# Edge pass of a graph layer in 48 steps of 18 + 16 tiles: edge products eight tiles at a time, count pairs and table products interleaved

## The diff under test

A step has 18 dense and 16 gathered tiles, so there are 48 steps instead of 46. A step has five phases instead of nine rounds, and four of them take eight tiles of edge products into the two PSUM banks (the last one takes two tiles), for which ScalarE runs two `relu` copies each. A phase has a count pair behind the edge products, then two look pairs and a run of 2 to 14 table products, then a second count pair. ScalarE's copies of counts and of edge products alternate in the matching order. The one-hot buffers for pairs grow from two to three, those for looks from three to four, and VectorE's work is put into the five phases.

```diff
-TD, TG = 18, 18
+TD, TG = 18, 16
-U = TS // 4
+LOOKS = [0, 2, 4, 6, 8, 9]
-UNITS_G = [(0, 2), (2, 4), (6, 4), (10, 4), (14, 4)]
+UNITS_G = [(0, 4), (4, 4), (8, 4), (12, 4)]
+U = UD + UG
+PHASES = [(0, 1), (2, 3), (4, 5), (6, 7), (8,)]
+NPH = len(PHASES)
+SPREAD_AT = [0, 8, 10, 24, 38, 49]
-RL = 3
+RL = 4
+PB = 3
...
# gpsimd
-                            pool.wait_ge(strip_ready if j % 2 else z_ps, (c - 1) * U + (j // 2 + 5))
+                            if j % 2:
+                                pool.wait_ge(pair_ps, (c - 1) * NA + (j // 2 + 6))
+                            else:
+                                pool.wait_ge(strip_ready, (c - 1) * NA + (j // 2 + 5))
...
-            def edge_mlp(c, u, k):
+            def edge_mlp(c, u, p):
...
+                if not (isinstance(c, int) and c * U + PHASES[p][0] < 1):
+                    pe.wait_ge(r_ready, c * U + PHASES[p][0])
+                pairs = pairs_of(p)
                 for odd in range(2):
                     rowsof = slice(odd * ED, odd * ED + ED)
-                    nc.tensor.matmul(z_bank[:, odd * 512:odd * 512 + 2 * D], ones_bf[rowsof, :],
-                                     bias_split[rowsof, 0, 0:2 * D], start=True, stop=False)
-                for j in range(2):
+                    nc.tensor.matmul(z_bank[:, odd * 512:odd * 512 + len(pairs) * D], ones_bf[rowsof, :],
+                                     bias_split[rowsof, 0, 0:len(pairs) * D], start=True, stop=False)
+                for j, pair in enumerate(pairs):
...
+            def look(c, p):
+                first, last = LOOKS[p], LOOKS[p + 1]
+                pe.wait_ge(low_t_ready, c * UL + last)
+                if not (isinstance(c, int) and c * UL + first < 1):
+                    pe.wait_ge(s_ready, c * UL + first)
...
# tensor, one step
-                for k in range(U):
+                for p in range(NPH):
+                    last = p == NPH - 1
                     if live(c):
-                        edge_mlp(c, u, k)
+                        edge_mlp(c, u, p)
+                    if live(c - 1) and p == 1:
+                        for i in range(UG):
+                            sum_gathered(c - 1, 1 - u, i)
+                    if live(c) and last:
+                        for k in range(UD):
+                            sum_dense(c, k)
+                    if live(c) and not last:
+                        count_pair(c, u, 2 * p + 1)
                     if live(c + 1):
-                        look(c + 1, k)
-                    if c == S and k == 0:
-                        for b in range(7):
-                            spread_rows(c - 1, 1 - u, b)
-                    elif c < S and live(c - 1) and 1 <= k < 8:
-                        spread_rows(c - 1, 1 - u, k - 1)
-                    if live(c):
-                        count_pair(c, u, k)
-                    if live(c - 2) and k == 2:
+                        look(c + 1, p)
+                    if c == S and p == 0:
+                        spread_rows(c - 1, 1 - u, 0, NBLK)
+                    elif c < S and live(c - 1) and SPREAD_AT[p] < SPREAD_AT[p + 1]:
+                        spread_rows(c - 1, 1 - u, SPREAD_AT[p], SPREAD_AT[p + 1])
+                    if live(c - 2) and p == 0:
                         window_gathered(c - 2)
                         window_dense(c - 2)
-                    if live(c - 1) and k in GATHERED_ROWS:
-                        for i in GATHERED_ROWS[k]:
-                            sum_gathered(c - 1, 1 - u, i)
-                    if live(c - 1) and k == 6:
+                    if live(c - 1) and last:
                         turn(c - 1)
-                    if live(c) and k in DENSE_ROWS:
-                        for i in DENSE_ROWS[k]:
-                            sum_dense(c, i)
+                    if live(c) and not last:
+                        count_pair(c, u, 2 * p + 2)
+                    if live(c + 1) and last:
+                        count_pair(c + 1, 1 - u, 0)
...
# scalar, one step
                     if live(c):
-                        relu(c, u, k)
-                        if k < NA:
-                            keep_counts(c, u, k)
+                        if p > 0:
+                            keep_counts(c, u, 2 * p)
+                        relu(c, u, 2 * p)
+                        if p == 1:
+                            relu(c, u, 2 * p + 1)
+                            keep_counts(c, u, 2 * p + 1)
+                        elif p < NPH - 1:
+                            keep_counts(c, u, 2 * p + 1)
+                            relu(c, u, 2 * p + 1)
...
# vector, one step
+                    if last:
+                        pairs_ahead(c + 1, 1 - u, 0)
+                    else:
+                        pairs_ahead(c, u, 2 * p + 2)
+                    if live(c + 1) and not last:
+                        for k in range(LOOKS[p + 1], LOOKS[p + 2]):
+                            turn_low(c + 1, 1 - u, k)
...
+                    if live(c - 1) and p == 0:
+                        scale_gathered(c - 1, 1 - u, 2)
+                        scale_gathered(c - 1, 1 - u, 3)
+                    if live(c) and p < 3:
+                        for j in range(2 * p, min(2 * p + 2, UD)):
+                            match_dense(c, j)
...
+                    if live(c) and p in (2, 3):
+                        for j in (range(0, 3) if p == 2 else range(3, UD)):
+                            scale_dense(c, u, j)
                     if live(c + 1):
-                        if k < UL - 1:
-                            turn_low(c + 1, 1 - u, k + 1)
-                        pick_s(c + 1, 1 - u, k)
...
+                        for k in range(LOOKS[p], LOOKS[p + 1]):
+                            pick_s(c + 1, 1 - u, k)
+                    if live(c) and p in (2, 3):
+                        match_gathered(c, 2 * p - 4)
+                        match_gathered(c, 2 * p - 3)
+                    if last:
+                        pairs_ahead(c + 1, 1 - u, 1)
+                    elif 2 * p + 3 < NA:
+                        pairs_ahead(c, u, 2 * p + 3)
...
```

More of the change, by code:

```diff
@@ L46 @@
 AP = 3
+ATTR_PAIRS = [0, 8, 15, 17]
+ATTR_PHASES = [0, 2, 4, 5]
 W = 7
+DT = TS // 2
+DC = DT * W
 GW = 32
@@ L52 @@
 NA = TD // 2
-HB = 7
 LB = 6
@@ L62 @@
 J = 2 * S
+assert J * DT == S * TS and DC <= 128
 DIV, SHIFT = 2675, 17
@@ L156, in build @@
         scaled_rows = work.rearrange("p (k d) -> p k d", k=NBLK)
-        tile_oh = work[:, 0:J * XC // 2].bitcast(BF16).rearrange("p (j w t) -> p j w t", w=W, t=TD)
+        tile_oh = work[:, 0:J * DC // 2].bitcast(BF16).rearrange("p (j w t) -> p j w t", w=W, t=DT)
         low_of = take(128 * J // 2).bitcast(BF16).rearrange("p (n j) -> p n j", j=J)
@@ L218, in build @@
         loop.low_t = take(RL * 2 * 128 // 2).bitcast(F16).rearrange("p (r t e) -> p r t e", r=RL, t=2)
-        loop.code_oh = take(2 * 2 * (CW + 1) // 2).bitcast(F16).rearrange("p (u t c) -> p u t c", u=2, t=2)
+        loop.code_oh = take(PB * 2 * (CW + 1) // 2).bitcast(F16).rearrange("p (u t c) -> p u t c", u=PB, t=2)
         loop.low_oh = take(2 * LB * 128 // 2).bitcast(F16).rearrange("p (u n t) -> p u n t", u=2, t=LB)
@@ L228, in build @@
         loop.turned = take(2 * WIN)
-        loop.picked = take(2 * LK)
+        loop.picked = take(4 * LK)
         (dst_in, edge_in, src_in, w_in, bias_in, split_in, consts, dve, scale_ready, normed, based, found, total_ready,
@@ L412, in begin_vector @@
             nc.vector.tensor_copy(pos_i[:, 2:3], part_f[:, :])
-            step(nc.vector.tensor_scalar(stat[:, 5, 5:6], part_f[:, :], 3641.0, None, ALU.mult))
+            step(nc.vector.tensor_scalar(stat[:, 5, 5:6], part_f[:, :], 3856.0, None, ALU.mult))
             step(nc.vector.tensor_copy(pos_i[:, 0:2], stat[:, 5, 4:6]))
@@ L859, in landings, with units, pairs_of, look_of @@
     return sum(16 * len(fetched(b, i)) for b in range(u, c + 1, 2))
+def units(k):
+    return (UNITS_D + UNITS_G)[k][1]
+def pairs_of(p):
+    first = sum(units(k) for k in range(PHASES[p][0])) // 2
+    return range(first, first + sum(units(k) for k in PHASES[p]) // 2)
+def look_of(pair):
+    return pair // UL * NPH + pair % UL // 2 + 1
 def live(c):
@@ L965, in attributes @@
                     if c >= 2:
-                        sp.wait_ge(z_ps, (c - 2) * U + (q + 1) * (U // AP))
-                    pairs = slice(q * (TS // 2 // AP), (q + 1) * (TS // 2 // AP))
+                        sp.wait_ge(z_ps, (c - 2) * NPH + ATTR_PHASES[q + 1])
+                    pairs = slice(ATTR_PAIRS[q], ATTR_PAIRS[q + 1])
                     sp.dma_start(attr[:, u, pairs, :], t["attr"][c, :, pairs, :]).then_inc(attr_in[u][q], 16)
@@ L1034, in edge_mlp @@
                         at = odd * 512 + j * D
-                        mm = nc.tensor.matmul(z_bank[:, at:at + D], attr[rowsof, u, 2 * k + j, :], w1e[rowsof, :],
-                                              start=False, stop=j == 1)
```

(98 more changed lines are left out.)

89 lines of the change are left out of this document (37 added, 52 removed).

## The program it belongs to

```python
N, E, D, ED = 6250, 206250, 128, 64            # dst is sorted
h = jnp.maximum(_layernorm(x, axis=-1), 0.0)
deg = jnp.maximum(zeros(n).at[dst].add(1.0), 1.0)
edge_weight = (deg[src] * deg[dst]) ** (-0.5)
edge_msg = jax.nn.relu(edge_attr @ W1e + b1e) @ W2e + b2e
messages = (h[src] + edge_msg) * edge_weight[:, None]
agg = jax.ops.segment_sum(messages, dst, num_segments=n)
combined = (1.0 + gin_eps) * h + agg
g = jax.nn.relu(combined @ W1n + b1n) @ W2n + b2n
out = g + h
out = out * jax.lax.rsqrt(jnp.mean(out * out, axis=-1, keepdims=True) + RMS_EPS) * rms_w
return x + out
```

## Baseline

| | |
|---|---|
| time, median of 3 | 1566.01 us (1565.04 to 1566.99) |
| profiled execution | 1570.69 us, span 1569.0 us |
| busy, share of the span | PE 78%, PEld 57%, DVE 62%, ACT 47%, POOL 52% |
| mean granted TensorE clock | 0.904 |
| DMA | 145.56 MB, mean 93 GB/s |

### One profiled run, no edit

How to read it: one execution, slowest core, us unless ns; L and a number is a source line. 1 busy time by engine, 2 the same in 40 slices (tenths; PEclk the granted TensorE clock), 3 DMA queues, 4 the chain that set the end, 5 groups by cost and what they waited for, 6 DMA issues and landing times. The chain is left out here.

```text
span 1569.0 us, 35277 instructions
## 1 busy us (share of the span) xinstructions
PE 1220.0 (78%) x12293; PEld 893.4 (57%) x12293; DVE 966.6 (62%) x4508; ACT 735.0 (47%) x1317; POOL 821.4 (52%) x826
## 2 busy tenths in 40 slices
PE   0437888788878888887888888788888888887886
PEld 0425565565556665665666566565656656665664
DVE  6985656666555665565656556556655665565538
ACT  7644444444444444444445444444444444444435
POOL 1156555555555555555555555555555555555625
PEclk9999889989998998998899889989988998998899
DMA  4143333333333332333323333323333232333145
GB/s 163 83 127 92 92 89 83 95 77 83 87 95 87 81 98 77 84 87 94 85 76 88 91 88 85 94 75 84 87 94 88 79 97 78 86 87 87 40 149 198
DMA packets 67388, 145.56 MB, mean 93 GB/s; under 512 B 24163, under 2 KB 25750, under 8 KB 66832
## 3 DMA queue, kind: packets, MB, share of 16 engines
q1 hardware_dynamic: 41120, 88.27, 18.2%
q0 software_dynamic: 25088, 51.83, 14.2%
q10 hardware_dynamic: 1008, 3.21, 0.6%
HBM read 136.67 MB, written 6.57 MB: 91 GB/s over the span
## 5 line engine op out<-in xcount | busy, mean ns | idle before, releaser
L1010 POOL DMA_INDIRECT arena<-node_rows,idx x784 | 778.2, 993 | 636.5 <-issue 274.9
L1170 ACT ACTIVATE arena<-bank 128x686 f16<-128x686 f32 x414 | 375.5, 907 | 243.8 <-PE bank L1080 131.5
L1236 DVE SCALAR_TENSOR_TENSOR arena<-iota_h,hi_f,bank 128x98 f32<-128x98 f32 x828 | 228.7, 314 | 380.9 <-PE bank L1045 335.3
L1035 PE MATMUL bank<-w1e,arena 64*128 64x128 f32 x3312 | 334.3, 310 | 65.3 <-issue 64.9
L1162 ACT ACTIVATE arena<-bank 128x512 f32<-128x512 f32 (+1 forms) x460 | 250.7, 556 | 216.8 <-PE bank L1035 143.4
L1091 PE MATMUL bank<-t_words,arena 128*126 128x256 f16 x2254 | 336.8, 295 | 0.0
L1035 PEld LDWEIGHTS bank<-w1e,arena 64*128 64x128 f32 x3312 | 279.4, 220 | 89.8 <-issue 89.8
L1220 DVE TENSOR_SCALAR arena<-iota_c,code 128x343 f16<-128x343 f16 x828 | 228.4, 319 | 78.1 <-remote 62.0
L1091 PEld LDWEIGHTS bank<-t_words,arena 128*126 128x126 f16 x2254 | 267.1, 149 | 1.1 <-issue 0.2
L1080 PE MATMUL bank<-arena 128*128 128x343 f16 x828 | 218.7, 350 | 57.8 <-ACT arena L1170 50.6
L1029 PE MATMUL bank<-bias_split,ones_bf 64*128 64x256 bf16 x828 | 129.7, 302 | 103.7 <-ACT arena L1162 65.4
(11 more groups left out here) (199 smaller groups left out, 944.4 us busy)
## 6 DMA issues: line engine op xcount, KB each, us to landing
arena<-in_attr SPq DMA_DIRECT2D x138, 384.0 KB
arena<-low_src SPq DMA_DIRECT2D x48, 288.0 KB, 5.6
arena<-node_rows,idx POOLq DMA_INDIRECT x784
node_rows<-arena SPq DMA_DIRECT2D x1, 3160.5 KB, 8.9
arena<-in_x ACTq DMA_DIRECT2D x7, 448.0 KB, 10.9
arena<-in_x SPq DMA_DIRECT2D x6, 512.0 KB, 12.9
out<-arena SPq DMA_DIRECT2D x12, 224.0 KB
arena<-node_rows SPq DMA_DIRECT2D x4, 516.0 KB, 9.6
```

The costliest lines, as they stand in the source:

```text
L1010: nc.gpsimd.indirect_dma_start(out=edge_rows[:, u, j, 0:ROW], out_offset=None, in_=table, in_offset=bass.IndirectOffsetOnAxis(ap=idx[:, u, ...
L1035: mm = nc.tensor.matmul(z_bank[:, at:at + D], attr[rowsof, u, 2 * k + j, :], w1e[rowsof, :], start=False, stop=j == 1)
L1170: nc.scalar.activation(strip[:, u, :, 2 * p * W:2 * p * W + 2 * W].rearrange("p k (t w) -> p t k w", t=2), pair_bank[:, :].rearrange("p (t ...
L1236: ins = nc.vector.scalar_tensor_tensor(out=loop.picked[:, j * LK:(j + 1) * LK], in0=iota_h[:, :], scalar=hi_f[:, column(c), at_slot], in1= ...
```

## Measured

The kernel now needs 3.8% less time.

The kernel after takes 1506.32 us (median; 1502.47 to 1509.22), against 1565.95 us for the kernel before: a ratio of 0.9619, 95% interval 0.9603 to 0.9634. The profiled execution of after takes 1505.9 us with a span of 1504.2 us.

A forecast was written before the change was run, and what follows sets the result against it. The prediction took TensorE to bound the loop: 48 steps of 28.1 us (30.7 less 0.8 for lighter work and 1.8 for gaps) are 1349 us, plus 153 us outside the loop, 1502 us, range 1445 to 1555.

The forecast's parts named there:

- Prologue, fill and epilogue: Outside the loop: 153 us of the kernel before, carried unchanged into the forecast time.
- the limit of the loop: In the loop: TensorE bounds it, busy 82% of the stretch, against 60% for VectorE and 46% for ScalarE.
- 28.1 forecast: Length of a loop step after the change in us: 30.7 less 0.8 for lighter work and 1.8 for gaps.
- the gaps were to shrink by 1.8 us a step: TensorE's waits for copies of edge products and counts, 2.5 us a step: 1.8 us taken as gone.
- 1588 us: Rival: in longer phases waits move to VectorE's one-hots and picks, gaps stay 5.4 us; slower overall had chance 0.13.
- the granted clock was to stay at 0.90: TensorE's clock in the loop: expected to stay at 0.90, with no time gained or lost by it.
- the bill for the smaller step: Two more loop steps, each step 0.8 us lighter: 48 steps of 29.9 us, 22 us more than before.

## Review

### Why the prediction was right on the time, and wrong on what paid

**The main cause.** The new order of a step won the time, and the smaller step cost some of it: with the order changed and 36 tiles kept in a step, the kernel took 1458.6 us (ratio 0.934), some 104 us less than before, of which the step of 34 tiles gives some 44 back. In the traces about half of what a step gained is TensorE's clock. In the kernel before, TensorE ran at 1.2 GHz for 6.4 of every 30.7 us; after the change for 2.8 of 27.9 us. Of the 2.8 us that a step became shorter, 1.65 are rows that no longer ran at half the clock (some 1.3 by the mean clocks of other executions of before, an estimate). Before, each of 33 falls came 1.3 to 5.0 us behind the 18 dense tiles summed in one block. With those sums spread over four rounds, and nothing else of the change, the kernel took 1516.1 us against 1564.3 us (ratio 0.970), and the time at 1.2 GHz fell to 3.3 us a step. That the clock by itself won these 48.2 us is argued from the rows' times and not shown.

**Where it was right.** Prologue, fill and epilogue stayed: the loop alone lost 62.5 us. TensorE stayed the limit of the loop, and VectorE and ScalarE did not become it. A step came out at 27.9 us against 28.1 forecast, and the kernel at 1506 us against 1502.

**First failed step: the gaps were to shrink by 1.8 us a step.** The argument was that five handovers replace nine, and that table products between two count pairs cover ScalarE's copy. The waits for edge products did go (49.5 to 0 us in 1000), but those for the copies of counts grew from 33.8 to 137.5 us, and the gaps stayed at 5.5 us a step. For gaps that stay the prediction itself had 1588 us. What it took for the price of a handover was mostly something else: ScalarE's copies came late because TensorE's own completion events did. In the kernel before, each of the 39 waits for a copy of counts from 300 to 1300 us followed an event that landed late, a median 1.9 us after the products' end as the trace draws it, and after the change such lateness covers up to 121 of 146 us of waiting. Table products between the pairs did not cover that, and fewer handovers did not remove it. With edge products put back to four tiles at a time, so with nine handovers again, the kernel took 1500.6 us (0.960), the same as the change (0.962): its gaps were 0.6 us a step longer, and its clock made up for it.

**Second failed step: the granted clock was to stay at 0.90.** It was read as a constant of the stretch. But the records hold only two levels, so 0.90 meant that some stretch of each step ran at half. That stretch was to be found in the trace of before, 6.8 us at half the clock in 29 of 33 steps and 3.4 us in the other four, right behind the block of sums. The mean went from 0.904 to 0.949, and this paid most of what the gaps did not.

**Third: the bill for the smaller step was too small.** Two more steps, each 0.8 us lighter, were to cost 22 us net. With the new order but 36 tiles in a step, the kernel took 1458.6 us (0.934), so the smaller step costs 0.9619 - 0.9338, some 44 us. Its rows did become lighter by 0.57 us, but that was lost to 0.7 us more at 1.2 GHz (worth 0.3 us of rows) and 0.24 us more gaps, so that a step of 34 tiles lasts as long as one of 36. The new order by itself won some 104 us where 83 (46 steps by 1.8 us) were forecast. The two errors, 21 and 22 us, nearly cancelled. That the sum came out 4 us off was luck.

**What is not settled.** Why the new order keeps the clock up is not shown piece by piece. It isn't table products at the step's boundary: without them the changed kernel was faster still (1434.8 us, 0.919, 0.5 us at 1.2 GHz a step). Nor is it that the block of sums has left the end of the step: put back there in the new order, it gave 1470.4 us (0.940, 0.7 us). Nor does less time at 1.2 GHz always give a shorter step. With rows of four it halved to 1.4 us, and the step stayed at 27.9 us, as its gaps rose to 6.1 us. In the old order with table products and the block of sums moved to fill the boundary, it halved to 3.1 us, and the kernel stayed at 1566.7 us (1.0015), as the gaps rose by 1.2 us a step: in 1000 us, 42 us were new waits for VectorE's looks, and the waits of the bias rows with no visible releaser rose by 46 us. Making the looks two at a time with it won nothing (0.996) and left 33 us of their waits, so what ate the time stays open. No run changed the clock and nothing else. The spread sums also did away with a late end of the block: the events by which TensorE signals the dense sums complete come a median 3.3 us behind the end that the trace draws, in the kernel before and with the boundary filled, 0.7 us with the sums spread and 0.9 us after the change. That is a rival to the clock which no run tested; it is not the whole either, since the fastest kernel (1434.8 us) has 2.2 us.

### What to carry to other kernels

A mean granted clock under 1 is not a constant: look for the stretch of a step in which TensorE ran at half its clock and for the work just ahead of it, because a change of order can move it; here spreading one block of small sums, one line of code, won 3%. Before you price a wait for another engine's copy, look at what that copy had itself waited for: here nearly all of the waits that were to be saved had begun with TensorE ending late, and as one of them left, another grew fourfold. When a change mixes an order with a size, time each alone, since the order here won 6.6% and the size gave 2.8% back.

### What the runs showed of the hardware

Engines that wait for TensorE can go on microseconds after the trace has its rows ending. In the kernel after, a phase's edge products (L1061) end by the trace at 730.72 us and its looks (L1074) at 732.49 us. ScalarE, which waits for the first, goes on at 734.49 us, 3.8 us later, and VectorE, which waits for the second, at 734.59 us, 2.1 us later:

```profile
729.67 1.05 PE L1061 MATMUL bank<-w1e,arena 64*128 64x128 f32 x16
...
732.16 0.33 PE L1074 MATMUL bank<-s_parts,arena 128*128 128x98 f16 x4
...
734.49 0.60 ACT L1195 ACTIVATE arena<-bank 128x512 f32<-128x512 f32 x1 [2.78 <-remote]
734.59 0.32 DVE L1277 SCALAR_TENSOR_TENSOR arena<-iota_h,hi_f,bank 128x98 f32<-128x98 f32 x1 [3.11 <-remote]
```

The Trainium skill ("Perfetto Trace Analysis", Per-instruction lifecycle) says that TensorE's end time is an estimate from the instruction's size and not an observation; the trace agrees, in that two waits for rows 1.8 us apart end within 0.1 us of each other. The events by which TensorE signals these rows settle which side is late: they stand at 734.47 us for the edge products, at 734.51 us for a count pair drawn as ended at 732.32 us, and at 734.57 us for the looks, and ScalarE and VectorE go on within 0.03 us of theirs. In the kernel before it is the block of dense sums, drawn as ended at 710.35 us: four of its five signals stand at 713.65 to 713.89 us, and ScalarE's copy of the sums (L1180) starts at 713.92 us. It waits so in every step (from 300 to 1300 us: us in total, times, longest):

```profile
ACT arena L1180 <- remote: 152.3, 33, 4.7
```

A wait that names "remote" as its releaser is here one for rows that had long ended by the trace, so part of what reads as a gap of TensorE may be work; whether TensorE worked or stood still in between, no run shows.

The kernel before took 1565 us on some chips and 1518 us on another, 3% less, which is why every ratio here is to the kernel before on the same chip.
